# The last group of a two-layer graph network worked in halves of two batches

**Profile.** One profiled execution on the slowest core, in us unless ns is written; L12 is line 12 of the kernel. 1 busy time (PEld: TensorE's weight loads), 2 busy tenths in 40 slices (PEclk: granted clock), 3 DMA queues, 4 the chain that ended last, 5 costly groups with the idle time before them and its releaser, 6 DMA issues.

```text
span 414.3 us, 5408 instructions
## 1 busy us (share of the span) xinstructions
PE 395.5 (95%) x1977; PEld 331.4 (80%) x1977; DVE 282.4 (68%) x802; ACT 129.0 (31%) x321; POOL 96.9 (23%) x88
## 2 busy tenths in 40 slices
PE   6999999999999999999999999999999999997846
PEld 5788876989878988887889878878899788894536
DVE  4979674757876685479327865792378657778883
ACT  3542323232131334433213344222134432213310
POOL 2010002114500532023225250321353205033000
PEclk9899999999999999999999999999999999999877
DMA  6900000000002300000232032003310420000202
GB/s 223 341 2 0 2 2 0 2 0 2 1 25 78 101 2 1 0 2 1 78 101 78 0 103 103 0 2 101 103 51 1 104 101 2 0 2 0 101 1 101
DMA packets 15532, 19.81 MB, mean 48 GB/s; under 512 B 1809, under 2 KB 9361, under 8 KB 15506
## 3 DMA queue, kind: packets, MB, share of 16 engines
q1 hardware_dynamic: 13410, 14.16, 10.1%
q0 software_dynamic: 1664, 5.25, 4.5%
q10 hardware_dynamic: 432, 0.07, 0.1%
HBM read 11.08 MB, written 8.39 MB: 47 GB/s over the span
## 4 chain that ended last, share of the span: by engine, by line
PE 87%; DVE 6%; issue 2%; DMA 2%; ACT 2%; POOL 1%; SPq 0%; DVEq 0%; POOLq 0%
PE bank L452 24%; PE bank L454 23%; PE bank L453 23%; PE bank L709 2%; PE bank L617 2%; PE bank L734 2%; DMA A<-in_adj 2%; PE bank L547 1%; PE bank L477 1%; POOL norm L343 1%; PE bank L673 1%; PE bank L685 1%; PE bank L772 1%; PE bank L721 1%; DVE lr L1155 1%
## 5 line engine op out<-in xcount | busy, mean ns | idle before, releaser
L1152 DVE TENSOR_TENSOR X<-bank,X 128x128 f32<-128x128 f32 (+2 forms) x96 | 35.9, 376 | 51.2 <-ACT B2h L871 29.8
L452 PE MATMUL bank<-Zh,Vh 128*128 128x384 f32 x192 | 66.1, 344 | 0.5 <-DVE B2l L1152 0.5
L454 PE MATMUL bank<-Zh,Vl 128*128 128x384 f32 x192 | 64.6, 337 | 0.0
L453 PE MATMUL bank<-Zl,Vh 128*128 128x384 f32 x192 | 64.6, 336 | 0.0
L887 ACT ACTIVATE Vh<-bank 128x512 fp32r<-128x512 f32 x48 | 28.3, 598 | 87.8 <-PE bank L454 87.3
L452 PE MATMUL bank<-MT_hi,x0h 128*128 128x512 f32 x128 | 52.1, 407 | 0.0
L454 PE MATMUL bank<-MT_hi,x0l 128*128 128x512 f32 x128 | 50.8, 397 | 0.0
L453 PE MATMUL bank<-MT_lo,x0h 128*128 128x512 f32 x128 | 50.6, 395 | 0.0
L1152 DVE TENSOR_TENSOR Vl<-bank,Vh 128x512 fp32r<-128x512 f32 x32 | 22.0, 688 | 36.2 <-ACT Vh L887 36.2
L452 PEld LDWEIGHTS bank<-Zh,Vh 128*128 128x128 f32 x192 | 36.1, 188 | 4.3 <-DVE B2l L1152 3.0
L361 POOL TENSOR_TENSOR X<-X,TB 128x512 f32<-128x512 f32 x16 | 22.7, 1450 | 66.5 <-DVE B2l L1152 66.5
(11 more groups left out here) (272 smaller groups left out, 794.9 us busy)
## 6 DMA issues: line engine op xcount, KB each, us to landing
X<-in_x SPq DMA_DIRECT2D x4, 1024.0 KB, 9.3
x_rows<-X SPq DMA_DIRECT2D x12, 256.0 KB, 2.3
out<-X SPq DMA_DIRECT2D x3, 1024.0 KB, 4.4
A<-in_adj SPq DMA_DIRECT2D x4, 256.0 KB, 6.4
y_rows<-yf SPq DMA_DIRECT2D x2, 512.0 KB
out<-X SPq DMA_DIRECT2D x1, 512.0 KB, 2.8
out<-X SPq DMA_DIRECT2D x2, 256.0 KB, 2.7
rows<-x_rows,gidx POOLq DMA_INDIRECT x12, 3.5
```

The lines of the kernel that those rows point to most:

```text
L452: pe.matmul(o, ah, bh, start=start, stop=False)
L453: pe.matmul(o, ah, bl, start=False, stop=False)
L454: return pe.matmul(o, al, bh, start=False, stop=stop)
L1152: return dve.tensor_tensor(o, x_, y_, op)
```

**Timings so far.**

- time, median of 3 runs: 412.88 us (412.68 to 413.27)
- the profiled execution: 416.08 us, its span 414.3 us
- mean granted TensorE clock: 0.979 of full speed
- TensorE matmul / weight load busy: 395.5 us (95%) / 331.4 us (80%)
- VectorE busy: 282.4 us (68%)
- ScalarE busy: 129.0 us (31%)
- GpSimd busy: 96.9 us (23%)
- chain that ended last, by engine: PE 87%, DVE 6%, issue 2%, DMA 2%, ACT 2%, POOL 1%

**Reference program.**

```python
def layer0(x, adj, alpha, w, d, fc_w, fc_b):        # x: [16, 512, 128]
    h = x @ fc_w.T + fc_b
    w_eff = w * clip(d, 0, 1) @ w.T
    for _ in range(8):
        ax = einsum('nm,bmd->bnd', adj, h)
        h = h + (sigmoid(alpha)[:, None] * 0.5 * (ax - h) + h @ w_eff - h + x) / 8
    return h

def layer1(H, W_lin, W_val, a, W_out, A0, src, dst):
    Xq, Xv = H @ W_lin.T, H @ W_val.T                # split in 4 heads of 32
    e = einsum('behd,hd->beh', leaky_relu(Xq[:, src] + Xq[:, dst], 0.2), a)
    e = e + log(A0[src, dst] + 1e-8)[None, :, None]
    attn = softmax of e over the edges that share a src
    Y = segment_sum(attn[..., None] * Xv[:, dst], src)
    return Y @ W_out.T

h = relu(layernorm(x));  x = x + layer0(h, ...)
h = relu(layernorm(x));  x = x + layer1(h, ...)
```

**Patch.** For the last group, both cube stages are cut in halves of two batches. The first half's stage 1 stands ahead of the blocks of batch 2 and its stage 2 ahead of those of batch 3, and the first half's additions, statistics and normalisation run on VectorE and GpSimd among the blocks of batch 3 and the second half's first stage. The second half's two stages follow the blocks of batch 3. The first half's gather, projection and softmax come behind the cubes, with the four `scatter` tiles of the group before put singly between steps of the edge stage. Node tiles 2 and 3 of the normalisation move from GpSimd to ScalarE (scale and bias with ReLU in one activation), with one more small VectorE operation for the bias (`end_offset`); GpSimd keeps the power -0.5 and the addition of the bias table, now in halves. The PSUM banks are dealt anew, and each half's scatter is whole instead of being split around the other half's projection.

```diff
@@ -226,11 +226,13 @@
 
             return v.rearrange("p (b d) -> p b d", b=2)
 
-        def end_cube_bank(t):
-            return (PA + PV)[t]
+        def end_cube_bank(h, stage, t):
+            if h == 0:
+                return (PV[0], PV[1], PA[1], PV[0])[t] if stage == 1 else (PV[1], PA[1], PV[0], PV[1])[t]
+            return (PV[0], PA[1], PV[1], PA[0])[t]
 
         def end_scatter_bank(h, t):
-            return (PA + (PV if h else PL))[t]
+            return (PZ + [PV[1], PA[0]])[t] if h else scatter_bank(t)
...
         def gather_bank(b, last):
-            return (PA + PV if last else PL + PL)[b][:, :]
+            return (PZ + [PV[0], PA[1]] if last else PL + PL)[b][:, :]
...
         def scatter_bank(t):
-            return (PL + PZ)[t]
+            return (PV[1], PA[0], PV[0], PA[1])[t]
...
+            def end_add_bias(h):
+
+                for t in range(NT):
+                    if t == 0:
+                        pool.wait_ge(S.z_lo, (NG - 1) * (GB * NT) + (2 * h + 2) * NT)
+                    pool.tensor_tensor(xh(h, t), xh(h, t), TB[:, t:t + 1, :].to_broadcast([P, 2, D]), ALU.add).then_inc(S.tb_added, 1)
...
-            def end_norm(h, t):
-
-                if t == 2:
-                    end_rstd(h)
-                    pool.wait_ge(end_std[h], 1)
-                if h:
-                    pool.wait_ge(End.h_lo, t + 1)
-                mean, rstd = [norm2[:, k, HALF * h:HALF * h + HALF].rearrange("p (b t) -> p b t", t=NT)[:, :, t:t + 1].to_broadcast([P, 2, D])
-                              for k in range(2)]
-                o = pairs(end_ht(t))
-                pool.tensor_tensor(o, xh(h, t), mean, ALU.subtract).then_inc(End.h_c, 1)
-                pool.wait_ge(End.h_c, 2 * h + t - 1)
-                pool.tensor_tensor(o, o, rstd, ALU.mult).then_inc(End.h_p, 1)
...
                     gather_sums(g - 2)
-                if not last:
+                if last:
+                    end_add_bias(0)
+                    end_rstd(0)
+                    end_add_bias(1)
+                    end_rstd(1)
+                else:
                     x0_norm(g + 1, 0)
-                add_bias(g)
-                if not last:
+                    add_bias(g)
                     x0_norm(g + 1, 1)
...
             def end_gather(g, b):
 
-                pe.wait_ge(End.x1, NT + b + 1)
+                if b < 2:
+                    pe.wait_ge(S.av_f, (NG - 2) * 2 + b + 1)
+                else:
+                    pe.wait_ge(End.x1, NT + b - 1)
                 o = gather_bank(b, True)
...
             def project(g, p, last=False):
 
-                if last:
-                    pe.wait_ge(S.s_out, NT - 2 + 2 * p)
-                ub, qb = project_banks(p, last)
+                if last and p == 0:
+                    pe.wait_ge(S.y_lo, ET)
+                elif last:
+                    pe.wait_ge(S.u_lr, g * 2 + 1)
+                    pe.wait_ge(S.q_cp, g * 2 + 1)
+                ub, qb = PL
...
             def project_out(g, p, last=False):
 
                 pe.wait_ge(S.av_f, g * 2 + (p + 1))
-                if last or p == 0:
-
-                    pe.wait_ge(S.u_lr, g * 2 + (p + 1 if last else 2))
-                    pe.wait_ge(S.q_cp, g * 2 + (p + 1 if last else 2))
+                if p == 0:
+                    pe.wait_ge(S.u_lr, g * 2 + 2)
+                    pe.wait_ge(S.q_cp, g * 2 + 2)
+                elif last:
+                    pe.wait_ge(End.y_lo, ET)
                 for t in range(ET):
                     for b in range(2 * p, 2 * p + 2):
-                        mm = pe.matmul(project_banks(p, last)[t][:, part(b)], vv[:, b, part(t)], outf[:, :], start=True, stop=True)
+                        mm = pe.matmul(PL[t][:, part(b)], vv[:, b, part(t)], outf[:, :], start=True, stop=True)
                 mm.then_inc(S.y_mm, 1)
...
             def scatter(t):
 
-                if t == 1:
-                    pe.wait_ge(S.y_lo, ET)
+                if t < 2:
+                    pe.wait_ge(End.x1, NT + 3 + t)
+                else:
+                    pe.wait_ge(S.g_hi, (NG - 1) * GB + t + 1)
...
-            def end_cube(h):
-
+            def end_cube_first(h, t):
+
+                if h == 0 and t == 0:
+                    pe.wait_ge(S.v_lo, NG * GB * POW)
+                    pe.wait_ge(S.z_lo, (NG - 1) * (GB * NT) + 2 * NT)
+                elif h == 0 and t == 3:
+                    pe.wait_ge(End.b_sum, 1)
+                elif h and t < 3:
+                    pe.wait_ge(End.x1, (3, 2, 4)[t])
+                elif h:
+                    pe.wait_ge(S.soft_step, (NG - 2) * SOFT + 1)
+                for m in range(NT):
+                    if h and t == 0:
+                        pe.wait_ge(S.z_lo, (NG - 1) * (GB * NT) + ((GB - 1) * NT + m + 1))
+                    mm = product(end_cube_bank(h, 1, t)[:, 0:HW], M3h[:, m, part(t)], M3l[:, m, part(t)],
+                                 B2h[:, m, half(h)], B2l[:, m, half(h)], m == 0, m == NT - 1)
+                mm.then_inc(End.b_mm, 1)
+
+            def end_cube_second(h, t):
+
+                if h == 0 and t == 3:
+                    pe.wait_ge(End.x1, 1)
+                for m in range(NT):
+                    if t == 0:
+                        pe.wait_ge(End.c_lo, h * NT + m + 1)
+                    mm = product(end_cube_bank(h, 2, t)[:, 0:HW], M3h[:, m, part(t)], M3l[:, m, part(t)],
+                                 Ch[:, m, half(h)], Cl[:, m, half(h)], m == 0, m == NT - 1)
+                mm.then_inc(End.a_mm, 1)
+
+            def end_scatter(h):
                 for t in range(NT):
-                    if h == 0 and t == 0:
-                        pe.wait_ge(S.a1_sum, NG * NT - 1)
-                        pe.wait_ge(S.v_lo, NG * GB * POW)
-                    if h:
-                        pe.wait_ge(End.x1, t + 1)
-                    for m in range(NT):
-                        if h == 0 and t == 0:
-                            pe.wait_ge(S.c_lo, (NG - 1) * NT + m + 1)
-                        mm = product(end_cube_bank(t)[:, 0:HW], M3h[:, m, part(t)], M3l[:, m, part(t)],
-                                     Ch[:, m, half(h)], Cl[:, m, half(h)], m == 0, m == NT - 1)
-                    mm.then_inc(End.a_mm, 1)
-
-            def end_scatter(h, t0, t1):
-                for t in range(t0, t1):
                     o = end_scatter_bank(h, t)[:, 0:HW]
-                    if h and t < 2:
-                        pe.wait_ge(End.s_out, t + 1)
+                    if h == 0:
+                        pe.wait_ge(S.s_out, t + 1)
+                    elif t >= 2:
+                        pe.wait_ge(End.s_out, t - 1)
                     for r in range(ET):
-                        if t == 0 or (t == 2 and h == 0):
+                        if t == 0:
                             pe.wait_ge(End.y_lo, h * ET + r + 1)
                         pe.matmul(o, scat[:, r, part(t)], Gh[:, r, half(h)], start=(r == 0), stop=False)
                         mm = pe.matmul(o, scat[:, r, part(t)], Gl[:, r, half(h)], start=False, stop=(r == ET - 1))
@@ -817,25 +832,34 @@
                 scores(l, 0)
                 gather(l, 2)
                 gather(l, 3)
+                if last:
+                    for t in range(NT):
+                        end_cube_first(0, t)
                 blocks(g, 2, 0, 2)
                 project(l, 1)
                 blocks(g, 2, 2, NT)
                 scores(l, 1)
+                if last:
+                    for t in range(NT):
+                        end_cube_second(0, t)
                 blocks(g, 3)
-                cube(g, 0, 1)
-                cube(g, 1, 1)
-                cube(g, 2, 1)
-                spread(l, 0)
-                spread(l, 1)
-                cube(g, 3, 1)
                 if last:
+                    for t in range(3):
+                        end_cube_first(1, t)
+                    spread(l, 0)
+                    spread(l, 1)
+                    end_cube_first(1, 3)
                     project_out(l, 0)
                     project_out(l, 1)
-                    end_cube(0)
-                    end_cube(1)
                     for t in range(NT):
-                        scatter(t)
...
             for g in range(1, NG):
                 body(g, g == NG - 1)
             l = NG - 1
-            for p in range(2):
-                end_gather(l, 2 * p)
-                end_gather(l, 2 * p + 1)
-                project(l, p, True)
-                scores(l, p, True)
+            end_gather(l, 0)
+            end_gather(l, 1)
+            scatter(0)
+            project(l, 0, True)
+            end_gather(l, 2)
+            scores(l, 0, True)
+            end_gather(l, 3)
+            scatter(1)
+            project(l, 1, True)
+            scatter(2)
+            scores(l, 1, True)
+            scatter(3)
             spread(l, 0, True)
             project_out(l, 0, True)
+            end_scatter(0)
             spread(l, 1, True)
```

(274 more changed lines are left out.)

13 lines of the change are left out of this document (3 added, 10 removed).

**Effect.** New time over old: 0.9939, so faster.

The changed kernel takes 411.03 us (median of 12 runs, 410.02 to 412.24) against 413.17 us for the kernel before on the same chips (median of 12 runs). The ratio is 0.9939, with a 95% interval of 0.9926 to 0.9953: 0.6% faster, clear of noise, 2.1 us by the medians. The forecast was 3.6 us less than before. The profiled execution took 411.25 us.

A forecast was written before the change was run, and what follows sets the result against it. TensorE was taken to bound the kernel until about 370 us, then a chain of dependent small steps. Terms: 4 - 2.8 + 2.85 = 4 us, less about 0.5 us for stalls, giving 409.3 us, between 405.8 and 413.2.

The forecast's parts named there:

- The second half's statistics start 4 us sooner: Behind the last cubes: with the first half finished earlier, statistics expected at 371.9 instead of 375.94, power some 4 us sooner.
- reading of the old cubes: Old order, from 370 us on: twelve of 28 matmuls are the last cube tile, so the cubes end near 371.4.
- The middle of the tail gives 2.8 us back: Leaky step, scores and second half's softmax: low parts, additions and edge copies put ahead or inside lose near 2.8 us.
- The first half's scatter leaves the path, 2.85 us: Ahead of the last projection: the first half's scatter, between 403.04 and 405.89, leaves the path, gaining 2.85 us.
- TensorE loses about 0.5 us to new stalls: Among the blocks and cubes: about 0.5 us lost, where VectorE takes on 14 first-half operations of 0.4 to 0.5 us each.
- The strongest way to the other side: Batch 3's blocks and second half's cubes: VectorE lags, TensorE idles 4 to 5 us, giving 414.5 us; slower had chance 0.10.

**Why the forecast held in its direction and range, and where its steps missed.**

The forecast was 409.3 us, 3.6 us less than before, and 2.1 us less was measured (411.03 against 413.17 us; ratio 0.9939, interval 0.9926 to 0.9953). **The main cause of the gain is that VectorE's queue no longer holds up the second half's statistics and normalisation behind the last cubes.** In the traces, counted from one instruction that both kernels have just ahead of the first changed matmul, the last statistics start 3.2 us earlier and the first half's scores 2.1 us earlier. Two parts of the change each relieve that queue, and each alone gave a gain that cannot be told from the whole: with the order of the changed kernel but GpSimd's normalisation the kernel took 0.9943 of the time before (0.9922 to 0.9965), and with ScalarE's normalisation alone in the old order 0.9936 (0.9914 to 0.9959). Together they gave 0.9939. They do not add.

- *The second half's statistics start 4 us sooner because the first half is finished earlier.* They start 3.2 us sooner, so the size was near. The reason was told in part only. VectorE's four pieces of normalisation took 2.71 us in the kernel before, where GpSimd normalised beside them, and 1.11 us in the second half of the changed kernel, where ScalarE did: a cost of 1.6 us that the prediction did not name. In the changed kernel's first half they took 2.08 us, as GpSimd's additions of the bias table ran beside them. With ScalarE's normalisation kept and the first half's normalisation put back behind the cubes, the statistics came only 0.7 us later and the time was the same (0.9941). The prediction also put 1.02 us ahead of these statistics down to the group before; about 0.4 of them are the second half's own last addition. Its reading of the old cubes was near: it had them end at 371.4 us, and the last one starts at 370.94 and takes 0.28 us. The Trainium skill, page "SBUF — State Buffer", section "Who interferes with whom", states that VectorE in its two-port modes, which tensor_scalar can use, and GpSimd contend for one pair of ports, and that the one that issues second is blocked for the whole instruction. The trace agrees that GpSimd's work beside them makes these pieces longer, 2.71 against 1.11 us for the same four; that the ports are the reason, no run here shows by itself.

- *The middle of the tail gives 2.8 us back to low parts and additions ahead of the first scores and to operations put into the second softmax.* This term was near. Of the 3.2 us at the statistics 2.1 are left at the first half's scores, and from the second half's scores to its spread it was 8.9 us before and 10.1 us after: 1.1 and 1.25 us lost, 2.3 or 2.4 together. Some of the added operations fell into waits for ScalarE. With the four additions of the group before narrowed to one feature of each batch, the spread came just 0.45 us earlier. Between the two scores the traces show 1.4 us more gain, but that is a fall of the clock during the second half's gather in the traced execution of the kernel before (granted clock 0.70 from 385 to 390 us). With ScalarE's normalisation alone, in the old order and without that fall, this stretch took 8.3 us, against 9.8 in the kernel before and 8.4 in the changed one.

- *The first half's scatter leaves the path, 2.85 us.* The time from the start of the last spread to that of the last projection fell by 1.9 us: the projection now waits 0.78 us for VectorE's weighted values, a wait that the scatter had covered. **Here the step failed that kept the result below the forecast: the prediction priced the rest of the end at unchanged durations, and TensorE's clock changed them.** In the changed kernel the granted clock is 0.50 from 396 us to the end of the last scatters (1.2 of 2.4 GHz); in the kernel before it was 0.50 too through the scatter on the path and the last projection, and rose to 1.00 at the start of the last sixteen scatter matmuls. The last scatter and its additions take 4.25 instead of 2.65 us, 1.6 us lost. With three scatter tiles put back between spread and projection the time did not change (0.9935, 0.9923 to 0.9948): 1.7 us more on the path, the same amount less at full clock. With 18 matmuls of no use in TensorE's waits the clock stayed at 1.00 and the kernel took 0.9865 of the time before (0.9851 to 0.9879), 3.1 us below the changed kernel. From 390 to 395 us, ahead of the fall, TensorE had been busy 2.02 of 5 us. The Trainium skill, page "TensorE: Matmul & The Clock Gate", section "What's actually happening", says that the throttled state is the default and that activity releases it; both the tiles put back and the filling matmuls agree.

- *TensorE loses about 0.5 us to new stalls.* The last cube matmul starts 1.0 us later (+43.40 against +42.40 us from the common instruction), which comes off the gain at the front, but hardly by stalls: in the 45 us behind that instruction TensorE is idle for 0.25 us, against 0.07 before. Part is the price of cutting matmuls in two. Those of 512 columns are 0.233 us apart and those of 256 columns 0.120, so that the 96 halves of the first cube stage cost about 0.3 us more than 48 whole ones (an estimate from these distances). The rest stays open.

- *The strongest way to the other side* was VectorE falling behind among the blocks and cubes, with TensorE idle for 4 to 5 us. It did not happen: in the stretches from 345 to 370 us TensorE is busy at least 4.81 of every 5 us.

That the total came as near as it did is partly luck. By the traces, without the fall of the clock in that of the kernel before, the steps add up to about 1.1 us (3.2, less 2.3 or 2.4, plus 1.9, less 1.6), and the medians differ by 2.1. The other 1.0 us these two traces do not place. The clock falls at different places in different executions, so that the medians hold an average that one trace of each kernel does not show.

Why the two parts do not add is shown in part. At the first half's scores the order alone gains 1.8 us, ScalarE's normalisation alone 1.4, and both together 2.1. With GpSimd's normalisation in the new order the second half's four pieces take 2.71 us again but the scores come 0.35 us later only; that TensorE is at the first projection meanwhile is the likely reason. With ScalarE's normalisation in the old order the first scores are 0.75 us behind the changed kernel, but the second softmax has less of other work in it and the last projection and scatters ran near full clock, so that its last addition ends 1.1 us earlier. How much of that holds in executions where the clock falls otherwise stays open.

**What to carry to other kernels.**

When work leaves the path near the end of a kernel, look at what it did for TensorE's clock: count the rest of the end at both levels of the clock, and fill the waits with idle matmuls if the fall costs more than they do. Before work of one engine is put earlier, ask why it is dear where it stands; here the engine beside it made it 2.4 times as long, and moving that neighbour by itself, without any new order, gave a gain that cannot be told from that of the whole change. Two remedies for the same wait are to be tried one at a time, as their gains need not add. Before two traces are subtracted, look whether one of them is an unusual execution; here 1.5 us of the difference was a fall of the clock in a single one.

**What the runs showed of the hardware that was not expected.**

- Four `TENSOR_SCALAR` of 128x128 fp32 took 2.71 us on VectorE beside GpSimd's normalisation (two-input operations of 0.62 us each), 2.08 us beside its additions of the bias table (0.78 us each), and 1.10 to 1.11 us with no GpSimd operation beside them.
- The clock goes with much of the spread between executions of one program. The changed kernel's twelve runs lie between 410.02 and 412.24 us, the two with the lowest mean clock (0.983) at 412.04 and 412.24, the four with the highest (0.992) at 410.02 to 411.11. With the waits filled, at a clock of 0.999 to 1.00, four runs lie within 0.6 us.
- The same list of TensorE's work met the fall at different places: with the narrowed additions on VectorE the last projection took 1.16 us in the traced execution, and 2.08 us in the changed kernel's.
